# Sixteen block transfers of a group, divided between two issuing engines by destination instead of by source

**Profile.** One profiled execution on the slowest core, in us unless ns is written; L12 is line 12 of the kernel. 1 busy time (PEld: TensorE's weight loads), 2 busy tenths in 40 slices (PEclk: granted clock), 3 DMA queues, 4 the chain that ended last, 5 costly groups with the idle time before them and its releaser, 6 DMA issues.

```text
span 915.8 us, 14910 instructions
## 1 busy us (share of the span) xinstructions
PE 901.1 (98%) x5533; PEld 828.7 (90%) x5533; DVE 624.1 (68%) x852; ACT 583.3 (64%) x801; POOL 356.0 (39%) x532
## 2 busy tenths in 40 slices
PE   7999999999999999999999999999999999999996
PEld 7999988878899999999999999999999999999996
DVE  6624241127787777787778778787878787878786
ACT  5233344457766866776687668676868686767753
POOL 0001011034544454464445445445544634454524
PEclk9999999999999999999999999999999999999999
DMA  9699997777999699879978988799869897996861
GB/s 329 217 366 389 384 364 261 261 221 186 240 254 245 165 224 253 242 162 236 269 204 171 262 227 221 191 262 205 223 183 283 190 236 185 263 199 174 205 121 61
DMA packets 177272, 213.69 MB, mean 233 GB/s; under 512 B 124480, under 2 KB 145598, under 8 KB 175152
## 3 DMA queue, kind: packets, MB, share of 16 engines
q1 hardware_dynamic: 162096, 184.02, 69.1%
q0 software_dynamic: 15104, 28.72, 16.9%
HBM read 110.70 MB, written 42.29 MB: 167 GB/s over the span
## 4 chain that ended last, share of the span: by engine, by line
PE 96%; DMA 1%; DVE 1%; SPq 1%; ACT 0%; issue 0%; ACTq 0%
PE ps L1130 34%; PE ps L1165 33%; PE ps L1096 13%; PE ps L1110 7%; PE ps L1203 6%; PE ps L1185 1%; DMA pt_lo<-turned 1%; SPq L425 1%; PE ps L1075 1%; DMA xraw<-in_x 0%; DVE pt_lo L887 0%; PE ps L1221 0%; DVE turned L879 0%; PE ps L1258 0%; DVE v_lo L893 0%
## 5 line engine op out<-in xcount | busy, mean ns | idle before, releaser
L1165 PE MATMUL ps<-pt_hi,v_hi 128*128 128x256 f32 (+1 forms) x844 | 241.5, 288 | 1.3 <-DVE pt_lo L887 1.3
L550 POOL DMA_DIRECT2D pt_lo<-turned x320 | 198.2, 627 | 96.1 <-PE ps L1165 69.9
L1165 PE MATMUL ps<-pt_hi,v_lo 128*128 128x256 f32 (+1 forms) x772 | 222.3, 288 | 0.0
L1165 PE MATMUL ps<-pt_lo,v_hi 128*128 128x256 f32 (+1 forms) x772 | 222.0, 288 | 0.0
L640 ACT ACTIVATE prob<-prob,nmin 128x1354 f32<-128x1354 f32 x88 | 125.6, 1427 | 126.6 <-DVE nmin L857 126.6
L1130 PE MATMUL ps<-k_hi,q_hi 128*128 128x512 f32 x528 | 194.7, 369 | 0.6 <-DVE nmin L857 0.6
L1130 PE MATMUL ps<-k_lo,q_hi 128*128 128x512 f32 x528 | 195.1, 370 | 0.0
L1130 PE MATMUL ps<-k_hi,q_lo 128*128 128x512 f32 x528 | 193.9, 367 | 0.0
L522 POOL TENSOR_TENSOR q_hi<-qraw,zeros 128x256 fp32r<-128x256 f32 x88 | 72.3, 821 | 301.4 <-PE ps L1130 296.4
L1165 PEld LDWEIGHTS ps<-pt_hi,v_hi 128*128 128x128 f32 x844 | 159.3, 189 | 1.8 <-issue 1.8
L887 DVE TENSOR_TENSOR pt_lo<-pt_lo,pt_hi 128x1280 fp32r<-128x1280 f32 (+1 forms) x80 | 136.1, 1702 | 24.1 <-ACT pt_hi L685 24.1
(11 more groups left out here) (116 smaller groups left out, 1340.2 us busy)
## 6 DMA issues: line engine op xcount, KB each, us to landing
edge<-e_spill SPq DMA_DIRECT2D x85, 677.0 KB, 6.9
pt_lo<-turned SPq DMA_DIRECT2D x192, 88.0 KB, 5.1
pt_lo<-turned POOLq DMA_DIRECT2D x192, 88.0 KB, 4.4
kraw<-k_spill SPq DMA_DIRECT2D x8, 1354.0 KB, 8.0
qraw<-q_spill SPq DMA_DIRECT2D x8, 1354.0 KB, 6.5
v_spill<-v_out SPq DMA_DIRECT2D x40, 256.0 KB, 3.2
vraw<-v_spill SPq DMA_DIRECT2D x8, 1280.0 KB
e_spill<-edge SPq DMA_DIRECT2D x11, 677.0 KB, 11.0
```

What stands on the lines that cost most here:

```text
L550: pool.dma_start(dst[SQ * q:SQ * q + SQ, 0:nb, a * WIDE[j]:a * WIDE[j] + w], src[SQ * a:SQ * a + SQ, q:BLOCKS:4, 0:w]).then_inc(moved_last ...
L1165: last = nc.tensor.matmul(o_ps[:, d, 0:c], v[:, d * P:(d + 1) * P], p[:, 0:c], start=k == 0 and n == 0, stop=k == TILES - 1 and n == len(t ...
```

**Old kernel.**

| what | value |
|---|---|
| median of 3 runs | 918.82 us (918.58 to 919.11) |
| the profiled execution's own time | 917.69 us |
| its span | 915.8 us |
| TensorE busy | 901.1 us (98%) |
| VectorE busy | 624.1 us (68%) |
| ScalarE busy | 583.3 us (64%) |
| GpSimd busy | 356.0 us (39%) |
| TensorE's granted clock, mean | 0.998 |
| HBM traffic | 167 GB/s over the span |

**Computes.**

```python
q = (x @ Wq).reshape(h, n, d)   # k, v alike; h = 8, n = 1354, d = 256
a = jnp.einsum('hnd,hmd->hnm', q, k) * d ** (-0.5)
a = a + adj + adj
mask = adj == 0.0
a = jnp.where(mask, -1000000.0, a)
a = jax.nn.softmax(a, axis=-1)
a = jnp.where(mask, 0.0, a)
out = jnp.einsum('hnm,hmd->hnd', a, v)
out = out.transpose(1, 0, 2).reshape(n, h * d)
y = layernorm(x + out @ Wout)
```

**Modification.** A group's sixteen transfers stay the same ones. Before, SyncE issued those of source slices 0 and 1 to all four quarters, and GpSimd those of slices 2 and 3. Now SyncE issues those of all four slices to quarters 0 and 1 (partitions 0 to 63 of `pt_lo`), and GpSimd those to quarters 2 and 3. Each still issues eight, with the same waits ahead of them and the same semaphores.

```diff
@@ shuffle(g), SyncE
-                for a in range(2):
+                for a in range(4):
                     w = min(WIDE[j], COLS[j] - a * WIDE[j])
-                    for q in range(4):
+                    for q in (0, 1):
                         nb = len(range(q, BLOCKS, 4))
                         sp.dma_start(dst[SQ * q:SQ * q + SQ, 0:nb, a * WIDE[j]:a * WIDE[j] + w],
                                      src[SQ * a:SQ * a + SQ, q:BLOCKS:4, 0:w]).then_inc(moved[g % 2], 16)
@@ shuffle_last(g), GpSimd
-                for a in (2, 3):
+                for a in range(4):
                     w = min(WIDE[j], COLS[j] - a * WIDE[j])
-                    for q in range(4):
+                    for q in (2, 3):
                         nb = len(range(q, BLOCKS, 4))
                         pool.dma_start(dst[SQ * q:SQ * q + SQ, 0:nb, a * WIDE[j]:a * WIDE[j] + w],
                                        src[SQ * a:SQ * a + SQ, q:BLOCKS:4, 0:w]).then_inc(moved_last[g % 2], 16)
```

**Estimate beforehand.** The prediction took TensorE to bound the kernel; nothing removed from it and 0 to 1 us at the exposed place gave 918.8 + 0.1 = 918.9 us. Range: 917.8 to 920.6 us, 8 times in 10.

**Effect.** The edit hardly moved the run time (+0.19%).

The changed kernel takes 920.72 us (median of 13 runs, 918.24 to 921.29), the kernel before, timed beside it, 918.36 us (13 runs, 917.44 to 920.85). The ratio over all the runs is 1.0019, 95% interval 1.001 to 1.0028: slower by about 1.7 us (the two medians are 2.4 us apart). The profiled execution took 920.82 us with a span of 919.0 us, against 917.69 and 915.8 before, so the two traces differ by 3.2 us, more than the typical loss.

The account below looks back on a forecast made before the run.

Parts of the forecast that it names:

- Within 0.2%, 918.9 us.: Whole kernel: forecast time 918.9 us, with chance 0.85 of staying within 0.2% of the kernel before.
- the sum: Whole kernel: nothing removed from TensorE, 0 to 1 us at the exposed place, so 918.8 + 0.1 us.
- TensorE bounds the kernel and steady groups have margin: TensorE busy 901.1 of 915.8 us; most landings early enough that half a microsecond either way stays off its chain.
- No transfer is removed or added, and each queue issues eight a group at 668 and 627 ns: Block transfers: same transfers, eight issues per queue a group, about 668 ns each on SyncE and 627 on GpSimd.
- The group still lands when the later queue is through, 8 x 0.67 + 5.0 = 10.4 us: Each group's landing: about 10.4 us after its last transpose, in a cycle of 17.7 us a group.
- The term for the exposed place: Group 1's transfer, about 223 to 230 us on the chain: moved by some tenths of a microsecond, 0 to 1 us.
- The strongest way to be slower: Writes to one partition half lengthen, landings slip, TensorE loses about 0.2 us in 38 groups: near 926 us; slower overall 0.11.

Follow-up runs that it names:

- the halves crossed: Changed kernel with SyncE writing quarters 0 and 2 and GpSimd quarters 1 and 3: 918.73 us, ratio 1.001 to the kernel before.
- the exchanged halves: Changed kernel with SyncE writing quarters 2 and 3 and GpSimd quarters 0 and 1: 921.09 us, ratio 1.0044 to the kernel before.

**Why the prediction was nearly right in time and wrong in cause.**

The main cause of the outcome: dividing by destination made both queues go through the four source slices in the same order, and SyncE's issues of block transfers slowed from a median of 793 to 1196 ns. SyncE issues in order, so the loads of 677 and 1354 KB behind group 37 (the third from the last) went out up to 2 us later and ran into the transfers of group 38, whose landing the last group, 39, has to wait for, since its buffer lies where group 38's blocks are read. TensorE then waited 2.4 us, and 0.5 before, in the output product near 895 us. Three runs close the links. With GpSimd's slice order rotated and nothing else, the issues are back at 818 ns and the time is 916.79 us, 0.9986 of before. With the division changed in group 37 alone, the time is 920.43 us, 1.0023 of before, as much as with the whole change (1.0019, 1.001 to 1.0028). With the load of x put ahead of group 37 in the changed kernel, the issues stay slow (1161 ns) and the time is 917.54 us, 0.9992 of before.

- **"Within 0.2%, 918.9 us."** The measured ratio of 1.0019 lies just inside 0.2%, but it is a loss clear of noise, some 1.7 us where the sum had 0.1. The median of 920.72 us is 0.12 us above the range's upper end of 920.6. That the class came true is luck: nothing in the sum or in the range stood for what happened at the end, and a loss only 0.01% larger would have been outside.
- **TensorE bounds the kernel and steady groups have margin: right.** Although SyncE was held 50% longer per issue, by the medians from 300 to 870 us, the output product that the chain shows near 836 us stood at 835.59 us against 835.78. With groups 0 to 37 divided the new way and the last two not, it stood at 835.28, and the kernel still took 921.01 us, 1.0031 of before.
- **"No transfer is removed or added, and each queue issues eight a group at 668 and 627 ns": the step that failed.** It took the duration of an issue as a property of the queue. The issues of a group differ by their place in it: in group 37 of the changed kernel SyncE's first two took 591 and 618 ns and the sixth to eighth 1430 to 1689. They grew in the kernel before too, to 1188 ns in the same group. That a late one waits for those ahead of it to drain, and that the other queue slows the draining, is the reading that fits; the runs show only that the other queue's order changes the issue times. Which transfers a queue gets was weighed; in which order the two queues then meet was not.
- **"The group still lands when the later queue is through, 8 x 0.67 + 5.0 = 10.4 us": right in kind, small in size.** Eight times the median issue is 5.4 us, but the eight of group 37 took 7.17 us before, since the late ones are the long ones. The slower issues did not make the steady landings later: in the middle groups (the 11th to the 35th) the last of SyncE's eight landed a median of 12.1 us after the first issue before and 11.5 us after. What the slow issues delay is what stands behind them in the queue.
- **The term for the exposed place was sized at 0 to 1 us and looked for at group 1: wrong place.** TensorE's wait there was 1.4 us after and 1.3 before. The exposed place is the end, where GpSimd's memset, which clears the last group's buffer and has to wait for group 38's landing, waited 5.6 us already before and 7.7 after. That wait could be read in the trace of before, and so could the bulk loads behind group 37. I looked at whom the block transfers release, and not at what stands behind their issue in the same queue.
- **"The strongest way to be slower": wrong in its cause and in its place.** It was that writes to one half alone would make the landings slip, at 926 us over 38 groups. With the halves crossed, so that each queue writes to both, the issues were as slow (1150 ns), and the loss is not spread over the groups. The Trainium skill's page SBUF — State Buffer, section "Door 1: The DMA port swizzle", says that partitions 0 to 31 and 0 to 63 alike reach 8 of the 16 DMA ports, the even ones, and 64 to 127 the odd ones. On the reading side the runs are in line with it but don't test it: 1196 ns when both queues go through the slices in one order, 818 ns when they read opposite halves. For the writes the 1150 ns show no such effect on the issues.
- **Size of the loss.** From the output product near 836 us to the one near 895 the profiled execution of the changed kernel took 1.86 us longer than before (60.09 and 58.23). With the load of x issued earlier it took 59.00, so 1.1 us of this belong to the bulk loads; the other 0.8 us are about what group 38's own new division added when it stood alone (58.97). In the profiled execution of the change, 1.67 us came from the later start of the last output product and 1.49 us from the clock at half speed after TensorE's idle 2.4 us. So a landing late by 2 us cost 3 in this execution; where the clock stayed up, as in the one with group 37 alone, the second part is missing.

Three things stay open. Whether it takes the same slice, or only the same half of the source, for the queues to disturb each other was not separated, since the rotated order avoids both; GpSimd is through with its eight issues in 5 us and SyncE in 9.3, so that they are at the same slice only for part of a group. Nor is it shown what the two queues share that slows them. And the exchanged halves took 1.0044 of before where the crossed ones took 1.001, with nearly equal issue times (1222 and 1150 ns). In their profiled executions the end took equally long (59.53 and 59.51 us); the exchanged one was 1.7 us behind by the output product near 836 us, where ScalarE had waited 1.3 us for one late landing near 640 us and TensorE 0.8 us behind it. Whether the half written has to do with that was not tried.

**What to carry to other kernels.**

When work is divided between two issuing queues, compare the orders in which they walk through it as well as the shares: here both went through the source partitions in one order, the issues of SyncE's queue stretched by half, and one rotated loop repaired it. Ask of a slower issue what stands behind it in the same queue, bulk loads above all, and where a buffer's reuse turns one late landing into the next one's late start. Here the steady part absorbed the delay, and the last groups paid it.

**What was not expected of the hardware.**

- Two queues that went through the same four slices of 32 partitions in the same order stretched SyncE's issues by half (793 to 1196 ns median) and left GpSimd's alone (627 to 630 ns). The slower issues came with landings no later than before (4.8 us from issue to landing before and 4.3 after, medians of both queues from 300 to 870 us), and the average share of busy DMA engines did not give them away: from 392 to 481 us it was 0.89 before and 0.86 after.
- The granted clock is not settled by one idle stretch's length. It fell to half after TensorE waited 2.4 us in the changed kernel, and stayed at 1.00 in the execution with the new division in group 37 alone, where the same wait was 2.5 us (stretch, length, busy us of PE, PEld, DVE, ACT and POOL, granted clock, DMA share, GB/s):

```profile
896.00:899.00 3.00, 0.54 (x5) 0.30 (x4) 2.85 (x4) 1.54 (x5) 0.00 (x0) 1.00 0.00 0
899.00:902.00 3.00, 3.00 (x24) 3.00 (x24) 2.51 (x3) 2.97 (x3) 0.00 (x0) 1.00 0.03 5
```

  What decides it was not tried.
